# Attention of a transformer layer: score tiles of four heads by 32 queries, and values streaming past the chances

## The chip, the cores and the metric

One core of a Trainium2 chip runs the program. The metric is device time in microseconds, the median of the runs. Besides a run's time there is one profiled execution, from which all rows below come.

## The reference

The input x is four sequences of 512 tokens by 1024, and each has a context of 64 rows. Layer norm, cross attention and a residual come first, then layer norm, a quantised feed-forward network and a second residual.

```python
H, KV, HD = (16, 4, 96)                       # 16 query heads in 4 groups, 96 wide
hidden = concatenate([context, latents], axis=1)     # 64 + 512 = 576 keys
q = latents @ Wq.T;  k = hidden @ Wk.T;  v = hidden @ Wv.T
scores = einsum('bkgqd,bksd->bkgqs', q, k) * scale
attn = softmax(scores, axis=-1)
out = einsum('bkgqs,bksd->bkgqd', attn, v)
x = x + out @ Wo.T
```

The feed-forward part rounds its inputs and weights to 8 bit steps and computes `qlinear(silu(gate) * up, w_down)`.

## The kernel before, in words

The kernel runs the attention of the four sequences one after the other, and the feed-forward network after it. A **step** is one head of one sequence, so 64 steps, and two more to finish. In step s TensorE computes the scores of head s, multiplies the chances (the softmax's results) of head s - 2 with the values, and does side work that stands in the table `SIDE` (L82): Q, K and V are projections, O00 to O37 are tiles of the out-projection (group, then half and token tile), G are gates of the feed-forward network, a minus means the sequence before, a and b are halves of a projection. What stands before the bar comes ahead of the value products, what stands behind it comes after them. `step_order` (L147) spreads the four score tiles of the head over the step. Nearly every factor is split into a high and a low float16 part, and a product is three matmuls: high by high, high by low, low by high.

Each engine works through one list in order, made from times that `engine_events` (L364) gives to every piece of work. All transfers of the attention go through SyncE's queue, the turns of the chances too.

A head's way is this. `score_tile` (L1031): for each of four tiles of 128 queries, queries of one head are the weights and the 576 keys stream past, as 512 and 64 columns, three times; two PSUM buffers alternate, so a tile waits for the exponentials of the tile before last. `row_max` on VectorE, `chances` on ScalarE (the exponential with its sum), `invert` on VectorE, `chances_scaled` on GpSimd (divides by the sum, times 512), `chances_hi` on ScalarE and `chances_lo` on GpSimd (the two float16 parts, 2 x 576 columns in `p_nat`). `turn_p` (L814) then turns them by a DMA transpose into `pT`, keys on partitions. `pv_tile` (L1048) has the values as weights (128 keys by 96) and lets 512 queries of `pT` stream past: 14 matmuls, into one PSUM bank `ps_o`. `out_hi` on ScalarE and `out_lo` on VectorE split the result, 96 rows by 512, into `o2`, which the out-projection takes as weights.

Because 96 rows fill three quarters of the 128 partitions, the fourth head of a group is packed: its rows lie in the last 32 partitions of the other three heads' tiles. `move_q` brings its queries out by three small DMAs, and `move_o` puts its outputs back in, from `o3`. The heads of a group are taken in the order 0, 1, 3, 2 (`HEADS`), and a head's first score tile waits for that head's queries alone.

Of the kernel before, what the change touches and what calls it, by code (L numbers as in the profile page):

```python
# [28 lines left out]
P_UP = 2.0 ** 9  # L29
AREA = 186368  # L30
# [25 lines left out]
HIGH, LOW = 5.0, 5.9  # L56
NF = 4
NN = 4
PB = 9
STEPS = H + 2  # L60
HEADS = (0, 1, 3, 2)
# [16 lines left out]
def out_units(kv):  # L78
# [45 lines left out]
def side_work(s):  # L124

    ahead, rest = [side_items(s // H, part) for part in SIDE[s].split("|")]
    values = [("PV", *divmod(s - 2, H), t) for t in range(ST)] if 2 <= s < B * H + 2 else []
    return ahead, values, rest
# [10 lines left out]
def cost(o):  # L139
    if o[0] == "PV":  # L140
        return (3 if o[3] < TT else 2) * 0.217
# [160 lines left out]
LAND, LATE, KEPT, TURN = 6.0, 5.0, 8.0, 6.4  # L302
# [61 lines left out]
def engine_events():  # L364
# [3 lines left out]
    for o in (o for step in ORDER for o in step):  # L368
        t = END[o]
        if o[0] == "S":  # L370
            b, j, k = o[1:]
            dve.append((t + -0.62, "max", b, j, k))
            dve.append((t + 2.0, "invert", b, j, k))
            act += [(t + 1.4, "exp", b, j, k), (t + HIGH, "high", b, j, k)]
            pool += [(t + 2.4, "scaled", b, j, k), (t + LOW, "low", b, j, k)]
            free = END["PV", *divmod(b * H + j - 2, H), TT] + 0.3 if b * H + j >= 2 else 0.0
            sp.append((max(t + TURN, free), "turn_p", b, j, k))
        elif o[0] == "PV" and o[3] == TT:
# [3 lines left out]
            if HEADS[j % G] == G - 1:  # L382
                sp.append((t + 0.78, "move_o", b, j // G))
        elif o[0] == "X" and o[3] == parts(o[2]) - 1:
# [6 lines left out]
            else:  # L391
                act.append((t + 0.1, "evac", b, u))
                dve.append((t + 2.2, "evac", b, u))
# [152 lines left out]
def attention_phase(nc, ctx, x, ctxT, wqT, wkT, wvT, woT, w_gu, w_dn, x2, wq_c, wo_c, gu_q, dn_q, kept,  # L546
# [102 lines left out]
    def head(b, j):  # L649

        return b * H + j
# [1303 lines left out]
```

## Time and profile before

| | before |
|---|---|
| median of 3 runs | 1550.12 us (1545.04 to 1554.08) |
| profiled execution, its own time | 1544.2 us |
| its span, first to last instruction | 1542.4 us |
| granted TensorE clock, mean | 0.994 |
| busy: PE / PEld / DVE / ACT / POOL | 1487.8 / 752.8 / 1098.9 / 636.8 / 649.7 us |

PE is TensorE's matmul side, PEld its loading of weights, DVE is VectorE, ACT ScalarE, POOL GpSimd, SPq SyncE's queue. Durations of matmuls are modelled and overlap, so the distance between two starts says what a matmul costs the stream. A share of DMA above 1 means that packets of a DMA engine overlap. In rows of a timeline the two numbers are the start and the duration in us; in brackets stands the idle time before, and what ended it.

### The profile page before, as it was taken

How to read it: one execution, taken by the hardware profiler on the slowest of the kernel's cores; microseconds unless marked ns; L12 is line 12 of the kernel's file. 1: busy time of each engine (PE TensorE's matmuls, PEld its weight loads, DVE VectorE, ACT ScalarE, POOL GpSimd, SP SyncE). 2: the span in 40 equal slices, each digit the busy share in tenths (PEclk: the TensorE clock that was granted, in tenths of full speed). 3: DMA queues.
4: the chain of work that ended last, by engine and by line, in shares of the span. 5: the costliest groups of instructions: out<-in, count | busy, mean ns of one | idle time of the engine just before them, and what ended most of it. 6: DMA issues, size and time to landing. Idle time of an engine off the chain costs nothing.

```text
span 1542.4 us, 23732 instructions
## 1 busy us (share of the span) xinstructions
PE 1487.8 (96%) x8007; PEld 752.8 (49%) x8007; DVE 1098.9 (71%) x2017; ACT 636.8 (41%) x1166; POOL 649.7 (42%) x843
## 2 busy tenths in 40 slices
PE   6999989999999999999999999978899999999999
PEld 3545445554444655444465544434444444444444
DVE  6345764666587456768566776763799999999996
ACT  4356554555456554555555555651111111111111
POOL 3178785555578545558755565671000000000000
PEclk9999999999999999999999999999999999999999
DMA  9199999889999985999989999997953333234233
GB/s 273 58 260 229 277 252 194 192 183 237 295 278 231 210 179 132 246 299 250 255 162 221 248 275 277 232 209 215 320 135 86 104 87 99 80 87 112 71 75 100
DMA packets 487663, 297.87 MB, mean 193 GB/s; under 512 B 405853, under 2 KB 444305, under 8 KB 486417
## 3 DMA queue, kind: packets, MB, share of 16 engines
q1 hardware_dynamic: 487569, 296.68, 77.8%
q8 instruction: 52, 0.85, 0.2%
q14 instruction: 42, 0.34, 0.1%
HBM read 143.13 MB, written 46.69 MB: 123 GB/s over the span
## 4 chain that ended last, share of the span: by engine, by line
PE 83%; SPq 7%; DMA 4%; DVE 3%; issue 1%; POOL 1%; ACT 1%; DVEq 0%; ACTq 0%
PE ps_s L1621 18%; PE ps_g L948 12%; PE ps_g L949 12%; PE ps_g L950 12%; PE ps_g L1666 9%; PE ps_s L1045 9%; SPq L819 4%; PE ps_o L1061 4%; PE ps_o L1062 4%; PE ps_o L1064 3%; DMA pT<-p_nat 2%; PE ps_s L1046 1%; SPq L799 1%; PE ps_g L1653 1%; DMA dn_q<-w_t 1%
## 5 line engine op out<-in xcount | busy, mean ns | idle before, releaser
L926 POOL TENSOR_TENSOR p_nat<-p_f,p_nat 128x512 f16<-128x512 f32 x256 | 304.4, 1189 | 106.0 <-ACT p_nat L1162 105.8
L921 POOL TENSOR_SCALAR p_f<-p_f,small 128x576 f32<-128x576 f32 x256 | 208.8, 816 | 286.8 <-DVE small L1284 286.0
L1279 DVE TENSOR_REDUCE small<-ps_s 128x1 f32<-128x576 f32 x256 | 192.2, 751 | 181.1 <-PE ps_s L1046 180.3
L1151 ACT ACTIVATE p_f<-ps_s,small 128x576 f32<-128x576 f32 x256 | 187.9, 734 | 161.6 <-DVE small L1279 157.8
L1162 ACT ACTIVATE p_nat<-p_f 128x576 f16<-128x576 f32 x256 | 173.3, 677 | 146.8 <-POOL p_f L921 80.3
L1621 PE MATMUL ps_s<-w_gu_sb,xT 128*128 128x512 bf16 (+1 forms) x1152 | 226.5, 357 | 5.7 <-DVE g_sb L1758 4.1
L1045 PE MATMUL ps_s<-k,q 96*128 96x512 f16 x768 | 223.5, 380 | 8.0 <-ACT p_f L1151 5.2
L1691 ACT ACTIVATE g_sb<-g_sb,sx 128x512 f32<-128x512 f32 (+1 forms) x128 | 74.5, 582 | 370.8 <-DVE g_sb L1758 328.4
L1606 POOL TENSOR_TENSOR rstd<-var_eps,minus_half 128x1 f32<-128x1 f32 x16 | 8.8, 547 | 419.9 <-DVE var_eps L1713 419.9
L1621 PEld LDWEIGHTS ps_s<-w_gu_sb,xT 128*128 128x128 bf16 x1152 | 112.3, 98 | 117.4 <-DVE g_sb L1758 8.8
L948 PE MATMUL ps_g<-xnT,wq 128*128 128x512 f16 x384 | 146.2, 381 | 3.3 <-DVE wq L1222 2.0
L948 PE MATMUL ps_g<-wo,o 128*128 128x512 f16 x384 | 145.7, 379 | 3.5 <-DVE x_acc L1347 1.9
L1046 PE MATMUL ps_s<-k,q 96*128 96x64 f16 x768 | 147.6, 192 | 0.0
L949 PE MATMUL ps_g<-xnT,wq 128*128 128x512 f16 x384 | 145.9, 380 | 0.0
L950 PE MATMUL ps_g<-xnT,wq 128*128 128x512 f16 x384 | 145.8, 380 | 0.0
L950 PE MATMUL ps_g<-wo,o 128*128 128x512 f16 x384 | 145.4, 379 | 0.0
L949 PE MATMUL ps_g<-wo,o 128*128 128x512 f16 x384 | 145.4, 379 | 0.0
L1061 PE MATMUL ps_o<-pT,v_lo 128*96 128x512 f16 x320 | 125.3, 391 | 16.1 <-DMA pT<-p_nat 14.3
L1666 PE MATMUL ps_g<-w_dn_sb,hT 128*128 128x512 bf16 x616 | 135.4, 379 | 0.9 <-issue 0.9
L1062 PE MATMUL ps_o<-pT,v_hi 128*96 128x512 f16 x320 | 123.6, 386 | 0.0
L1045 PEld LDWEIGHTS ps_s<-k,q 96*128 96x128 f16 x768 | 74.6, 97 | 99.3 <-issue 6.1
L1284 DVE RECIPROCAL small<-small 128x1 f32<-128x1 f32 x256 | 39.6, 155 | 96.7 <-ACT p_f L1151 95.8
(124 smaller groups left out, 2490.2 us busy)
## 6 DMA issues: line engine op xcount, KB each, us to landing
w_in<-w_gu SPq DMA_DIRECT2D x40, 512.0 KB, 4.7
wq<-wq_c SPq DMA_DIRECT2D x36, 512.0 KB, 5.1
wo<-wo_c SPq DMA_DIRECT2D x24, 768.0 KB, 5.7
gu_q<-w_t SPq DMA_DIRECT2D x44, 256.0 KB, 4.6
w_in<-w_dn SPq DMA_DIRECT2D x8, 1376.0 KB, 7.0
x_ln<-x SPq DMA_DIRECT2D x17, 512.0 KB, 3.5
x_acc<-x SPq DMA_DIRECT2D x4, 2048.0 KB, 8.9
x<-x_acc SPq DMA_DIRECT2D x8, 1024.0 KB, 8.6
```

The source lines that it names most:

```text
L921: nc.gpsimd.tensor_scalar(f, f, inv_sum[:, j % 2, t:t + 1], P_UP, ALU.mult, ALU.mult).then_inc(p_scaled, 1)
L926: nc.gpsimd.tensor_tensor(h[:, S + C:2 * S], f[:, 0:T], h[:, 0:T], ALU.subtract)
L948: nc.tensor.matmul(o, l_hi, r_hi, start=(first and i == 0), stop=False)
L949: nc.tensor.matmul(o, l_hi, r_lo, start=False, stop=False)
L950: mm = nc.tensor.matmul(o, l_lo, r_hi, start=False, stop=(last and i == len(pairs) - 1))
L1045: nc.tensor.matmul(o[:, 0:T], l, k2[0:HD, hl, kv, 0:T], start=(i == 0), stop=(i == 2))
L1061: nc.tensor.matmul(o, v_lo[:, row, kv, :], p[:, t, :], start=(t == 0), stop=False)
L1062: mm = nc.tensor.matmul(o, v_hi[:, row, kv, :], p[:, t, :], start=False, stop=(t == TT))
L1151: nc.scalar.activation(p_f[:, tile(b, j, t) % NF, :], scores(t), ACT.Exp, bias=neg_max[:, j % 2, t:t + 1], accum_out=sums[:, j % 2, t:t + ...
L1279: nc.vector.tensor_reduce(neg_max[:, j % 2, t:t + 1], scores(t), AX.X, ALU.max, negate=True).then_inc(mx_done, 1)
L1621: mm = nc.tensor.matmul(ps_gu[n % NR][:, 0:nb * 32], x[:, k, :], w[:, n0:n0 + nb, k * 32:(k + 1) * 32], start=(k == 0), stop=(k == KD - 1))
L1666: mm = nc.tensor.matmul(ps_d[h][:], hT[:, c, :], w_dn[:, c // KC, 16 * h:16 * h + 16, c % KC * 32:(c % KC + 1) * 32], start=(c == 0), stop ...
```

## The change

Score tiles are cut another way. The four tiles of a step no longer hold 128 neighbouring queries of one head each: the weights are every 16th query of all four heads of the group (4 x 32), so step j of a group covers a quarter of the queries for all four heads. The first tile of a group thus needs the queries of all four heads. Partition and token correspond differently, so `x_acc` is loaded and stored with four neighbouring tokens on a partition.

The softmax is no longer divided before the value product. 512 comes into the exponential by its logarithm, which VectorE adds to the negated maximum; the sums are inverted once a step; GpSimd's scaling is gone. In the value product the chances are the weights, and 96 value columns stream past; each query tile waits for its own turn. The outputs, 128 rows by 96 for each of four tiles, are divided by their sums as they leave PSUM, and VectorE turns them in 32 by 32 blocks into `o2`. `move_o` and `o3` are gone. Out-projection tile t of a group needs step t of the group alone. The table `SIDE` and the times for the lists are changed with this.

```diff
-HIGH, LOW = 5.0, 5.9
+HIGH, LOW = 2.5, 3.4
+NI = 3
-HEADS = (0, 1, 3, 2)
 SIDE = (
-    "L20 L21 |", "Q10 |", "Q11 |", "Q12 |", "Q20 |", "Q21 |", "Q22 O00 |", "O01 | O02 O03 O04",
+    "L20 L21 |", "Q10 |", "Q11 Q12a |", "Q12b |", "Q20 |", "Q21 |", "Q22 O00 |", "O01 | O02 O03 O04",
...
-    "-O35 | -O36 -O37", "Q21a | Q21b Q22", "O00 | O01 O02 O03", "Q30a | Q30b O04", "O05 | O06 O07 Q31", "Q32 O10 |",
-    "O11 O12 O13 |", "O14 O15 |", "O16 O17 |", "O20 |", "O21 |",
-    "| -T -O22 -O23 -O24 -O25", "-O26 G0 G1 G2 | -O27 G3 -O30 -O31 -O32 -O33 -O34 -O35 -O36 -O37",
+    "-O34 | -O35 -O36 -O37", "Q21a | Q21b Q22", "O00 | O01 O02 O03", "Q30a | Q30b O04", "O05 | O06 Q31", "Q32 | O07",
+    "O10 | O11 O12", "O13 | O14 O15", "O16 O17 | O20", "O21 | O22 O23", "O24 | O25 O26",
+    "-O27 | -T -O30 -O31", "G0 G1 -O32 | -O34 -O35 G2 G3 -O36 -O33 -O37",
 )
...
-LAND, LATE, KEPT, TURN = 6.0, 5.0, 8.0, 6.4
+LAND, LATE, KEPT, TURN = 6.0, 5.0, 8.0, 4.2
...
+    def queries(j, t, half):
+        kv, first = j // G, j % G + G * t
+        return q2[0:HD, kv % 2, half, :, :].rearrange("p g (i s) -> p s (g i)", s=4 * TT)[:, first, :]
+    def out_part(t, half):
+        return o_nat[:, half, :, t, :]
+    def out_sum(t):
+        return ps_o[:, t * HD:(t + 1) * HD]
+    def out_sums(t):
+        return out_sum(t).rearrange("p (c i) -> p c i", c=QC)
...
         def turn_p(b, j, t):
-            if t == 0 and head(b, j) >= 2:
-                sp.wait_ge(pv_done, head(b, j) - 1)
+            if head(b, j) >= 2:
+                sp.wait_ge(pv_done, tile(b, j, t) - 2 * TT + 1)
...
-        def chances_scaled(b, j, t):
-            f = p_f[:, tile(b, j, t) % NF, :]
-            pool.wait_ge(inv_done, tile(b, j, t) + 1)
-            nc.gpsimd.tensor_scalar(f, f, inv_sum[:, j % 2, t:t + 1], P_UP, ALU.mult, ALU.mult).then_inc(p_scaled, 1)
...
         def score_tile(b, j, t):
-            kv, g = group_of(j)
-            if t == 0:
-                queries_ready(pe, b, kv, g)
+            kv = j // G
+            if j % G == 0 and t == 0:
+                pe.wait_ge(q_moved, (b * KV + kv + 1) * QC * EV)
...
-            qs = slice(t * P, (t + 1) * P)
-            qh, ql = q2[0:HD, kv % 2, 0, g, qs], q2[0:HD, kv % 2, 1, g, qs]
+            qh, ql = queries(j, t, 0), queries(j, t, 1)
...
         def pv_tile(b, j, t):
...
-                for i in range(TT):
-                    pe.wait_ge(p_turned[i], (head(b, j) + 1) * EV)
-            o = ps_o[0:HD, :]
-            p = pT[:, j % 2, :, :]
-            row = t if t < TT else TT + b % 2
-            nc.tensor.matmul(o, v_lo[:, row, kv, :], p[:, t, :], start=(t == 0), stop=False)
-            mm = nc.tensor.matmul(o, v_hi[:, row, kv, :], p[:, t, :], start=False, stop=(t == TT))
-            if t < TT:
-                nc.tensor.matmul(o, v_hi[:, t, kv, :], p[:, ST + t, :], start=False, stop=False)
-            else:
-                mm.then_inc(pv_done, 1)
+            pe.wait_ge(p_turned[t], (head(b, j) + 1) * EV)
+            p = pT[:, j % 2, :, t * P:(t + 1) * P]
+            for m in range(ST):
+                row = m if m < TT else TT + b % 2
+                nc.tensor.matmul(out_sum(t), p[:, m, :], v_lo[:, row, kv, :], start=(m == 0), stop=False)
+                nc.tensor.matmul(out_sum(t), p[:, m, :], v_hi[:, row, kv, :], start=False, stop=False)
+            for m in range(TT):
+                mm = nc.tensor.matmul(out_sum(t), p[:, ST + m, :], v_hi[:, m, kv, :], start=False, stop=(m == TT - 1))
+            mm.then_inc(pv_done, 1)
...
         def out_hi(b, j):
...
-            nc.scalar.activation(out_rows(j)[0], ps_o[0:HD, :], ACT.Copy, scale=1.0 / P_UP).then_inc(o_hi_s, 1)
+            for t in range(TT):
+                ins = nc.scalar.activation(out_part(t, 0), out_sums(t), ACT.Copy, scale=inverse(b, j, t))
+            ins.then_inc(o_hi_s, 1)
...
         def row_max(b, j, t):
...
+            nc.vector.tensor_reduce(top, scores(t), AX.X, ALU.max, negate=True).then_inc(mx_raw, 1)
+            dve.wait_ge(mx_raw, n + 1)
+            nc.vector.tensor_scalar(top, top, LOG_P_UP, None, ALU.add).then_inc(mx_done, 1)
+        def invert(b, j):
+            n = head(b, j) % NI
+            dve.wait_ge(p_done, tile(b, j, TT - 1) + 1)
+            nc.vector.reciprocal(inv_sum[:, n, :], sums[:, n, :]).then_inc(inv_done, 1)
         def out_lo(b, j):
...
+            for t in range(TT):
+                ins = nc.vector.scalar_tensor_tensor(out_part(t, 1), out_sums(t), inverse(b, j, t), out_part(t, 0),
+                                                     ALU.mult, ALU.subtract)
+            ins.then_inc(o_lo_s, 1)
+        def turn_o(b, j):
+            kv, t = divmod(j, G)
+            dve.wait_ge(o_lo_s, head(b, j) + 1)
...
+            nc.vector.transpose(o2[:, kv % 2, t, :, :].rearrange("p c (i k) -> p c k i", k=TT),
+                                o_nat[:].rearrange("p h c k i -> p (h c) k i")).then_inc(o_turned, 1)
```

## Rows read from the trace of the kernel before

**Rows 1.** The page: span, and busy time (share of the span) and instructions.

```profile
span 1542.4 us, 23732 instructions
PE 1487.8 (96%) x8007; PEld 752.8 (49%) x8007; DVE 1098.9 (71%) x2017; ACT 636.8 (41%) x1166; POOL 649.7 (42%) x843
```

**Rows 2.** The page: the chain that ended last, by engine.

```profile
PE 83%; SPq 7%; DMA 4%; DVE 3%; issue 1%; POOL 1%; ACT 1%; DVEq 0%; ACTq 0%
```

**Rows 3.** Stretches: length, busy PE PEld DVE ACT POOL, granted clock, DMA share, GB/s.

```profile
28.00:1045.00 1017.00, 986.44 (x5524) 507.89 (x5522) 653.67 (x1162) 545.81 (x1016) 626.36 (x806) 0.99 0.94 226
...
700.00:750.00 50.00, 48.38 (x261) 23.68 (x260) 39.20 (x73) 29.89 (x56) 41.39 (x52) 1.00 1.10 247
...
1000.00:1050.00 50.00, 35.52 (x174) 16.54 (x175) 27.84 (x53) 23.77 (x50) 35.35 (x48) 0.91 1.00 221
```

**Rows 4.** Timeline, matmuls and weight loads of a score tile and of value products.

```profile
600.46 0.19 PE L1046 MATMUL ps_s<-k,q 96*128 96x64 f16 x1
600.47 0.10 PEld L1045 LDWEIGHTS ps_s<-k,q 96*128 96x128 f16 x1
600.49 0.38 PE L1045 MATMUL ps_s<-k,q 96*128 96x512 f16 x1
...
600.71 0.19 PE L1046 MATMUL ps_s<-k,q 96*128 96x64 f16 x1
...
601.56 0.12 PEld L1061 LDWEIGHTS ps_o<-pT,v_lo 128*96 128x96 f16 x1 [0.73 <-DVE v_lo L1259]
...
601.60 0.12 PEld L1062 LDWEIGHTS ps_o<-pT,v_hi 128*96 128x96 f16 x1
```

**Rows 5.** Timeline, twelve matmuls of the last down-projection, merged.

```profile
1537.28 1.47 PE L1653 MATMUL ps_g<-w_dn_sb,w_first 128*128 128x256 bf16 x12
```

**Rows 6.** Groups of PE by line and shape: count, busy us and mean ns, idle before.

```profile
L1045 PE MATMUL ps_s<-k,q 96*128 96x512 f16 x768 | 223.5, 380 | 8.0 <-ACT p_f L1151 5.2 <-DVE q L1269 2.7
...
L1061 PE MATMUL ps_o<-pT,v_lo 128*96 128x512 f16 x320 | 125.3, 391 | 16.1 <-DMA pT<-p_nat 14.3 <-DVE o L1289 1.4 <-DVE v_lo L1259 0.4
...
L1064 PE MATMUL ps_o<-pT,v_hi 128*96 128x512 f16 x256 | 99.1, 387 | 0.0
```

**Rows 7.** Groups of GpSimd, VectorE and ScalarE by line and shape.

```profile
L921 POOL TENSOR_SCALAR p_f<-p_f,small 128x576 f32<-128x576 f32 x256 | 208.8, 816 | 286.8 <-DVE small L1284 286.0
...
L1334 DVE STREAM_TRANSPOSE w_t<-w_int 128x1024 bf16<-128x1024 bf16 x40 | 49.4, 1234 | 0.3 <-issue 0.3
...
L1289 DVE SCALAR_TENSOR_TENSOR o<-ps_o,o 96x512 f16<-96x512 f32 x64 | 43.2, 675 | 38.5 <-ACT o L1171 38.4
L1284 DVE RECIPROCAL small<-small 128x1 f32<-128x1 f32 x256 | 39.6, 155 | 96.7 <-ACT p_f L1151 95.8
...
L1771 DVE TENSOR_TENSOR g_sb<-ps_s,s_gu 128x176 f32<-128x176 f32 x64 | 21.2, 331 | 0.0
...
L1312 DVE TENSOR_SCALAR s_w<-small 128x1 f32<-128x1 f32 x48 | 7.4, 154 | 1.7
...
L1171 ACT ACTIVATE o<-ps_o 96x512 f16<-96x512 f32 x64 | 37.6, 588 | 83.3 <-PE ps_o L1062 83.3
...
L1126 ACT ACTIVATE s_row<-ps_g 52x128 f32<-52x128 f32 x1 | 0.3, 258 | 0.0
```

**Rows 8.** Waits: who waited for whom, us in total, times, longest.

```profile
PE ps_o L1061 <- DMA pT<-p_nat: 14.3, 5, 6.5
...
SPq L818 <- POOL p_nat L927: 103.1, 59, 10.7
```

**Rows 9.** DMA issues: the queries of the fourth head, KB, us to landing.

```profile
q<-q SPq DMA_DIRECT2D x48, 64.0 KB, 3.1
```

**Rows 10.** Timeline of PE, end of the attention.

```profile
1045.96 0.63 PE L1061 MATMUL ps_o<-pT,v_lo 128*96 128x512 f16 x1 [6.54 <-DMA pT<-p_nat]
...
1068.93 0.38 PE L1062 MATMUL ps_o<-pT,v_hi 128*96 128x512 f16 x1
...
1089.92 1.25 PE L1621 MATMUL ps_s<-w_gu_sb,xT 128*128 128x512 bf16 x5 [1.40 <-DVE g_sb L1758]
```

More of the change, by code:

```diff
@@ L1 @@
+import math
 from contextlib import ExitStack
@@ L29 @@
 P_UP = 2.0 ** 9
+LOG_P_UP = math.log(P_UP)
 AREA = 186368
@@ L126, in side_work @@
     ahead, rest = [side_items(s // H, part) for part in SIDE[s].split("|")]
-    values = [("PV", *divmod(s - 2, H), t) for t in range(ST)] if 2 <= s < B * H + 2 else []
+    values = [("PV", *divmod(s - 2, H), t) for t in range(TT)] if 2 <= s < B * H + 2 else []
     return ahead, values, rest
@@ L140, in cost @@
     if o[0] == "PV":
-        return (3 if o[3] < TT else 2) * 0.217
+        return (3 * TT + 2) * 0.0425
     if o[0] == "G":
@@ L406, in engine_events @@
     e, last = START[B], B - 1
-    values = END["PV", last, H - 1, TT]
+    values = END["PV", last, H - 1, TT - 1]
     sp += [(e - 68.0, "ln_tile", 0), (e - 47.0, "x_transpose", 0), (e - 42.0, "ln_tile", 1), (values + 4.0, "x_transpose", 1),
@@ L433 @@
 ACT_ORDER, DVE_ORDER, POOL_ORDER, SP_ORDER = engine_events()
+HEAD_STEPS = [(what, a[0] * H + a[1]) for _, what, *a in DVE_ORDER if what in ("invert", "out_lo")]
+assert all(HEAD_STEPS.index(("out_lo", h)) < HEAD_STEPS.index(("invert", h + NI)) for h in range(B * H - NI))
 def splits_before(n, slot):
@@ L561, in attention_phase @@
     var_eps, rstd = small[:, 8:12], small[:, 12:16]
-    sums, inv_sum, neg_max = [small[:, a:a + 8].rearrange("p (j t) -> p j t", j=2) for a in (16, 24, 32)]
-    w_amax, w_inv = small[:, 40:42], small[:, 42:43]
+    sums, inv_sum = [small[:, a:a + NI * TT].rearrange("p (j t) -> p j t", j=NI) for a in (16, 28)]
+    neg_max = small[:, 40:48].rearrange("p (j t) -> p j t", j=2)
+    w_amax, w_inv = small[:, 48:50], small[:, 50:51]
     ps_g, ps_s = kept.ps_g, kept.ps_s
@@ L719, in turned_to @@
         return (0, CUT) if wide(k) else ((k % 2) * D, D)
-    def queries_ready(eng, b, kv, g):
-        src = None if b == 0 and kv == 0 else (b - 1 if kv == 0 else b)
-        if g == G - 1:
-            eng.wait_ge(q_moved, (head(b, 0) // G + kv + 1) * QC * EV)
-        else:
-            evacuated(eng, (src, ("Q", kv, g)))
     def sync(sp):
@@ L833, in move_k @@
                 sp.dma_start(k2[32 * c:32 * c + 32, :, G - 1, :], k2[HD:P, :, c, :]).then_inc(k_moved, EV)
-        def move_o(b, kv):
-            sp.wait_ge(o_lo_s, head(b, kv * G + HEADS.index(G - 1)) + 1)
-            for c in range(QC):
-                sp.dma_start(o2[HD:P, kv % 2, :, c, :], o3[32 * c:32 * c + 32, :, :]).then_inc(o_moved, EV)
         def store_x(b, h):
@@ L1010, in out_proj @@
             b, (_, kv, t, h) = use
-            if t == 0 and h == 0:
-                pe.wait_ge(o_lo_s, head(b, (kv + 1) * G))
-                pe.wait_ge(o_moved, (b * KV + kv + 1) * QC * EV)
+            if h == 0:
+                pe.wait_ge(o_turned, head(b, kv * G + t) + 1)
             if t == 0:
@@ L1151, in chances @@
             nc.scalar.activation(p_f[:, tile(b, j, t) % NF, :], scores(t), ACT.Exp, bias=neg_max[:, j % 2, t:t + 1],
-                                 accum_out=sums[:, j % 2, t:t + 1]).then_inc(p_done, 1)
+                                 accum_out=sums[:, head(b, j) % NI, t:t + 1]).then_inc(p_done, 1)
         def chances_hi(b, j, t):
-            act.wait_ge(p_scaled, tile(b, j, t) + 1)
+            act.wait_ge(p_done, tile(b, j, t) + 1)
             if head(b, j):
@@ L1932 @@
             for kv in range(KV)]
+    out_rows = [[kv * G * HD + g * HD + 32 * c + i for c in range(QC) for g in range(G) for i in range(32)]
+                for kv in range(KV)]
     chunked = lambda w: w.reshape(KD, P, -1).transpose(1, 0, 2).reshape(P, -1)
@@ L1939 @@
         "wvT": chunked(f("L0_xattn_Wv").T),
-        "woT": _np.stack([wo[:, r].T.reshape(QC, P, 2, D // 2).transpose(1, 2, 0, 3).reshape(P, QC * D) for r in rows]),
+        "woT": _np.stack([w.T.reshape(QC, P, 2, D // 2).transpose(1, 2, 0, 3).reshape(P, QC * D)
+                         for w in (wo[:, r] for r in out_rows)]),
     }
```

83 lines of the change are left out of this document (35 added, 48 removed), and 10 rows, old and new, of the table SIDE.

## The prediction

> **What bounds the kernel now.** I read the page first. TensorE (PE) is busy 1487.8 of 1542.4 us, 96% [rows 1], and the chain that ended last runs through PE for 83% of the span, with 7% in the transfer queue (SPq) and 4% in DMA [rows 2]. A change is therefore worth what it takes out of PE's own stream, as long as nothing else becomes late. A busy matmul on that page can be a pipelined one, so the second view is the busy time by stretch: from 28 to 1045 us, which is the attention, PE stands idle for 1017 - 986.4 = 30.6 us, and 14.5 of these lie in the last 50 us alone (35.52 busy of 50, granted clock 0.91 where every other stretch I read has 1.00 or nearly) [rows 3]. The reader is to see there too that DMA is close to full (share 0.94, and 1.10 from 700 to 750) and VectorE is not (654 of 1017, but 39.2 of 50 at its densest). The third view is the timeline of PE, read by starts, not by durations: from one start to the next is what a matmul costs the stream. A 512 column one costs 0.22 us (600.49 to 600.71) and a 64 column one 0.03 (600.46 to 600.49), and within these 0.03 a new set of weights was loaded too (600.47) [rows 4]. Twelve matmuls of 256 columns fill 1.47 us [rows 5]; less the tail by which a recorded matmul outlasts its step (0.38 - 0.22 [rows 4]) that is (1.47 - 0.16)/12 = 0.109 each. All three are columns at 2.4 GHz plus about 2.4 ns: 215.7, 109 and 29 ns.
>
> **The change part by part.**
>
> *The value products.* Before, a head has 14 matmuls of 512 columns with values as weights: 320 + 320 + 256 = 896 over 64 heads (L1062 has the count of L1061) [rows 6]. After, the chances are the weights, and 96 value columns stream: 14 per query tile, 56 per head, 3584 in all, each 96/2.4 + 2.4 = 42.4 ns if the law above holds. Per head 14 x 0.2157 = 3.02 us becomes 56 x 0.0424 = 2.37; times 64, 193.3 us becomes 152.0: **-41.3 us**, all of it on the path. The new thing is that load and matmul alternate every 42 ns for a long run. The trace shows a pair in 29 ns, but alone between long ones, and a sustained run only at 109 ns a pair [rows 4, 5]. Those are the bounds: at 29 ns the stream would be 56 x 0.029 = 1.62 us a head (-89 us; excluded, as 96 columns take 40 ns at 2.4 GHz), at 109 it would be 6.1 us (+197). I take 42.4, nearest to the row with the narrow matmul. The 128 column load that it needs is the kind that fitted into 0.03.
>
> The Trainium skill, "TensorE: Matmul & The Clock Gate", section "Back-to-back issue gap", speaks against this: it gives a sustained stream of load and matmul pairs about 81 ns at 128 columns and about 131 ns at 512. The second figure does not agree with this trace, where 512 columns take 216 ns; the first no row here tests. By it a head's value products would be an estimated 4.5 us and the time some 97 us longer than before, in place of 41 shorter.
>
> *Score tiles.* The tile counts stay (256 tiles of six matmuls, 768 of them 512 wide [rows 6]). Only the weights are new: 128 query columns picked at a step of 16 elements. A load of the fast kind hides under the 64 column matmul. The row of another kind is the 96 column load of L1061: the next load starts 0.04 us after it (601.56, 601.60), against 0.02 to 0.03 for 128 columns [rows 4]. If the strided load went at that slower pace, 128 columns would take 128/96 x 0.042 = 0.056, 0.027 more than the 64 column matmul hides; two of the three 512 column loads of a tile follow such a matmul, 512 in all: +14 us. The bounds are 0 and +14; I take 0, as count and type of the weights are those of the fast row. The same page, section "Weight-path perf modes", says that the fast load holds for 128 weights that are not FP32, packed or strided; no run here shows the strided one, and it moves my chance for +14 down, not the sum.
>
> *Softmax chain.* GpSimd loses 256 scalings of 0.816 us; VectorE loses 192 of 256 reciprocals (0.155) and gains 256 small additions of 512's logarithm (0.154, as L1312), each behind its own maximum [rows 7]. From score to turned chances a tile loses 0.82 + 0.16 and gains about 0.2: some 0.8 us sooner. PE's value products then wait for one query tile's turn, not for four. PE waited 14.3 us in 5 places for those turns, the longest 6.5 [rows 8]; the queue itself waited 103 us for the chances' low parts, which is slack in it. Of the waits outside the last 50 us I take half: **-3 us** (bounds 0 and -7.8, 14.3 less the longest).
>
> *Leaving PSUM.* ScalarE: four divisions of 128x96 for one of 96x512 (0.588). From that and 52x128 (0.258), 96 columns cost 0.23, so 0.92: +0.33 x 64 = 21 us on an engine that is busy 41% of the span [rows 1]. VectorE: four subtractions of 96 columns (0.25 each, from 0.331 for 176 and 0.675 for 512) for one of 0.675: +0.33 x 64 = +21; one turn of 768 columns in 32 by 32 blocks, between 768/1024 x 1.234 = 0.93 and 1.234: 0.96 x 64 = +61 [rows 7]. With +39 additions and -30 reciprocals VectorE gains 91 us, 1.4 us a head, and goes to 75% of the shorter attention, and to some 87% where it was 39.2 of 50 [rows 3]. Behind the turn wait the next maxima, and PE's score tile after next waits for these. Hidden where a score tile comes every 4 us (1017/256); where VectorE is dense it costs something: bounds 0 and +10, taken **+3**. The sums of the next head wait until the old ones are read; that is some 2.5 us after the last product, and at least a projection half lies between. 48 moves of the fourth head's output leave the queue, cost nothing on PE, and give DMA some room.
>
> *Queries.* Now the first score tile of a group needs all its queries, moved ones too. The order brings the last of them two steps ahead, except in the first sequence before group 1: the second half of Q12 stands at the head of step 3, and about 4.7 us of work (three score tiles, the value products) lies behind it. Eviction (about 0.59 + 0.68, by the 96x512 rows [rows 7]), three issues and a landing of 3.1 [rows 9] need about 7: **+3** (0 to 6).
>
> *The tail.* Out-projections of 1.95 us move from the last two steps into steps 57 to 63, which PE sat out in part. Before, the second last head's products wait 6.54 us at 1045.96, the last products start at 1068.93, and the gate that waits for VectorE's first reading starts at 1089.92 with 1.40 idle, 20.8 us after [rows 10]. After, five out-projections (9 x 0.2157 = 1.94 each) and two gate groups, about 12.7 us, are left behind the last products, in place of nine and one, 19, so that chain will show as some 8 us of idle; but the 14.5 idle us of the last attention stretch, and the half clock that they brought, should mostly go: -16 (that idle time and a little of the clock) + 7 = **-9** (0 to -15).
>
> **The sum.** The profiled execution took 1544.2 us: 1544.2 - 41.3 - 3 + 3 + 3 - 9 = 1496.9. The median of the runs shown is 1550.1, 6 us above the profiled one, so I state **1498**. Its own range is 1480 to 1512.
>
> **Rivals.**
> *Narrow pairs don't stream* (the slower end). If a load can't start until the matmul ahead is through, a pair costs load and matmul in sequence, 42 + 27 = 69 ns, which is also the middle of the 29 and 109 that rows show. A head then takes 3.87 us, +54 in place of -41: 1544.2 + 54 - 6 = 1592. It decides from 54 ns a pair on (3.02/56). For it: no sustained narrow run is in the trace. Against: the 0.03 us with a load inside. The page's 81 ns would end near 1636. Chance 0.13.
> *The strided load is slow.* +14: 1512. For: no strided weights in the trace. Against: the pace of the fast row depends on nothing that the trace shows to change. Chance 0.14.
> *DMA or VectorE becomes the bound.* DMA share 0.94 over attention and 1.10 at its densest; shortened by 5% and with the moves gone it would be 0.98. If half the gain in attention is lost to late turns and dense VectorE, 1497 + 25 = 1522. For: the queue's 7% of the chain. Against: its 103 us of waiting. Chance 0.15.
> *Forecast*: 0.58.
>
> **How the numbers follow.** Two of ten may fall outside: 0.13 of the slow pairs and a little below. The range is 1478 to 1545, with the upper end at the case where both smaller rivals come together. What a measurement can tell from no change is about 0.5%, 7.8 us. Faster by more: nearly all of the forecast, nine tenths of the strided and eight tenths of the bound case, 0.57 + 0.12 + 0.11, less a little for what I don't see: 0.77. Within: 0.08. Slower: the pairs and a few mishaps, 0.15.
>
> **What would show it.** Starts of neighbouring value products 42 ns apart (69 or more: the first rival). The 64 column score matmul still 0.03 from the next one (0.06: the second). PE's idle time from 28 us to the end of attention under 25 us, with the granted clock near 1.00 in the last stretch; if it is above 40, the third rival. A wait of some 3 us at the fifth head's first score tile, and some 8 us of idle before the first gate after the last out-projection. The turn near 0.96 us. The forecast is wrong if PE's stream is not shorter by about 41 us, whatever the end time says.

## The result, and the profile after

The changed kernel takes **1578.19 us** (median of 4 runs, 1570.9 to 1587.82) against 1549.82 for the kernel before it on the same chip: ratio **1.0188, 95% interval 1.0124 to 1.0251**. It is slower; the forecast was 1498, and the measured time lies above the range. The profiled execution took 1570.9 us, with a span of 1569.2. Its page, span and busy time:

```profile
span 1569.2 us, 29324 instructions
PE 1478.7 (94%) x10695; PEld 860.7 (55%) x10695; DVE 1244.9 (79%) x2337; ACT 675.8 (43%) x1358; POOL 446.0 (28%) x587
```

Against [rows 1] VectorE has gained 146 us and GpSimd lost 204. The same page, the chain that ended last:

```profile
PE 63%; SPq 13%; DVE 11%; DMA 6%; issue 4%; ACT 2%; POOL 2%; DVEq 0%; ACTq 0%
```

PE had 83% of it [rows 2]. A fifth of the span has moved from PE to the transfer queue, VectorE and DMA. The stretches (length, busy PE PEld DVE ACT POOL, granted clock, DMA share, GB/s):

```profile
28.00:1060.00 1032.00, 972.43 (x7987) 607.69 (x7985) 777.80 (x1438) 571.54 (x1174) 412.30 (x537) 0.98 0.92 217
1010.00:1060.00 50.00, 45.97 (x424) 29.20 (x425) 43.96 (x83) 30.68 (x67) 23.34 (x33) 0.97 1.05 253
```

PE stands idle for 1032 - 972.4 = 59.6 us, where it was 30.6 [rows 3]; the prediction had named 40 as the mark of its third rival, in which DMA or VectorE becomes the bound. PE's waits, the longest groups (us in total, times, longest):

```profile
PE ps_s L1034 <- ACT p_f L1139: 22.6, 20, 4.0
PE ps_s L1034 <- DMA q<-q: 13.5, 5, 5.7
PE ps_g L939 <- DVE xnT L1233: 12.8, 1, 12.8
PE ps_g L939 <- DMA xnT<-xh: 11.0, 3, 4.5
PE ps_o L1050 <- DVE v_lo L1248: 5.7, 3, 2.7
PE ps_g L939 <- DVE x_acc L1348: 5.0, 2, 4.3
```

The wait for turned chances [rows 8] is gone. In its place score tiles wait for exponentials, and for moved queries; projections wait for the next sequence's turned tokens.

**The account closes.** If each PE step, from one matmul's start to the next, is given its columns at 2.4 GHz plus 2.4 ns, as in the prediction, PE's stream is 1468.2 us before and 1426.9 after: -41.3. What steps take beyond that is 58.8 before and 126.1 after: +67.3. The first step starts 0.8 later. Together -41.3 + 67.3 + 0.8 = 26.8, which is the difference of the spans. The -41.3 is the law's and not a measurement; that the value products follow it is shown by their starts below. So 67 us that were not forecast covered the gain: some 23 lie between score matmuls (the weight loads, below), some 36 are the growth of PE's waits (17.4 exponentials, 13.5 moved queries, 11.0 tokens, 5.3 values, and smaller ones, less 14.3 for the turns). The other 8 may be the clock (0.98 where [rows 3] has 0.99, over some 1000 us); no run separates them.

The value products in the timeline of PE (start us, duration us):

```profile
1076.07 0.21 PE L1051 MATMUL ps_o<-v_hi,pT 128*128 128x96 f16 x1
1076.11 0.21 PE L1050 MATMUL ps_o<-v_lo,pT 128*128 128x96 f16 x1
1076.15 0.21 PE L1051 MATMUL ps_o<-v_hi,pT 128*128 128x96 f16 x1
1076.19 0.21 PE L1050 MATMUL ps_o<-v_lo,pT 128*128 128x96 f16 x1
1076.24 0.21 PE L1051 MATMUL ps_o<-v_hi,pT 128*128 128x96 f16 x1
```

Neighbours start 42 ns apart, each with a load of 128 weights of its own (98 ns by its record, started ahead). The Trainium skill, "TensorE: Matmul & The Clock Gate", section "Back-to-back issue gap", gives a sustained stream of such pairs about 81 ns at 128 columns; by it, as the prediction worked out, a head's products would take an estimated 4.5 us. They take 56 x 0.042 = 2.4, and the trace decides. Summed over the whole trace from start to start, idle times left out, the value products took 201.9 us before and take 156.5 now, 45 less. A score tile in the same trace:

```profile
601.13 0.38 PE L1034 MATMUL ps_s<-k,q 96*128 96x512 f16 x1
...
601.35 0.19 PE L1035 MATMUL ps_s<-k,q 96*128 96x64 f16 x1
601.35 0.14 PEld L1034 LDWEIGHTS ps_s<-k,q 96*128 96x128 f16 x1
601.38 0.41 PE L1034 MATMUL ps_s<-k,q 96*128 96x512 f16 x1
601.39 0.17 PEld L1035 LDWEIGHTS ps_s<-k,q 96*128 96x128 f16 x1
601.63 0.19 PE L1035 MATMUL ps_s<-k,q 96*128 96x64 f16 x1
601.63 0.14 PEld L1034 LDWEIGHTS ps_s<-k,q 96*128 96x128 f16 x1
601.66 0.42 PE L1034 MATMUL ps_s<-k,q 96*128 96x512 f16 x1
```

The matmul after the 64 column one (601.63) still starts 0.03 later, as before. But from the second pair on the step from 512 to 64 columns is 0.25 (601.38 to 601.63) where [rows 4] has 0.22. The loads take 0.14 and 0.17 where they took 0.10. How they hold the stream up these rows do not show, as the records of two loads overlap (601.35 to 601.49, 601.39 to 601.56); that they do is shown below, where the long step goes with the long loads. Groups by line (busy us, mean ns):

```profile
L1035 PEld LDWEIGHTS ps_s<-k,q 96*128 96x128 f16 x768 | 124.6, 162 | 9.5 <-issue 0.5
...
L1290 DVE STREAM_TRANSPOSE o<-o_nat 128x768 f16<-128x768 f16 x64 | 122.4, 1912 | 1.5
...
L1159 ACT ACTIVATE o_nat<-ps_o,small 128x96 f16<-128x96 f32 x256 | 66.0, 340 | 72.1 <-PE ps_o L1053 43.9 <-issue 28.3
L1281 DVE SCALAR_TENSOR_TENSOR o_nat<-ps_o,small,o_nat 128x96 f16<-128x96 f32 x256 | 63.0, 309 | 30.1 <-ACT o_nat L1159 30.0
...
L1271 DVE TENSOR_SCALAR small<-small 128x1 f32<-128x1 f32 x256 | 39.4, 154 | 8.8
```

The turn takes twice the 0.96 us that the prediction took, and half as much again as its upper bound of 1.234 [rows 7]; the outputs on leaving PSUM cost 0.34 and 0.31 each for 0.23 and 0.25.

### The profile page after: what moved, and what is told of

Its sections match the earlier page's. It is cut to its first block, busy times and chain, and to the rows that moved or that the text cites. A ratio compares the mean times of both kernels' runs of the same rounds, so it can differ in the third digit from the quotient of the medians.

```text
span 1569.2 us, 29324 instructions
## 1 busy us (share of the span) xinstructions
PE 1478.7 (94%) x10695; PEld 860.7 (55%) x10695; DVE 1244.9 (79%) x2337; ACT 675.8 (43%) x1358; POOL 446.0 (28%) x587
## 4 chain that ended last, share of the span: by engine, by line
PE 63%; SPq 13%; DVE 11%; DMA 6%; issue 4%; ACT 2%; POOL 2%; DVEq 0%; ACTq 0%
PE ps_s L1622 17%; PE ps_g L1667 9%; PE ps_g L939 8%; PE ps_g L940 8%; PE ps_g L941 8%; SPq L822 7%; PE ps_s L1034 6%; SPq L802 2%; PE ps_o L1050 2%; PE ps_o L1051 2%; DVE small L1269 2%; DVE o L1290 2%; PE ps_o L1053 1%; DVE w_t L1335 1%; DMA xnT<-xh 1%
## 5 line engine op out<-in xcount | busy, mean ns | idle before, releaser
L1034 PE MATMUL ps_s<-k,q 96*128 96x512 f16 x768 | 247.1, 412 | 36.2 <-ACT p_f L1139 22.6
L1034 PEld LDWEIGHTS ps_s<-k,q 96*128 96x128 f16 x768 | 110.7, 144 | 104.7 <-ACT p_f L1139 31.0
L939 PE MATMUL ps_g<-xnT,wq 128*128 128x512 f16 x384 | 148.7, 387 | 13.8 <-DMA xnT<-xh 11.0
L939 PE MATMUL ps_g<-wo,o 128*128 128x512 f16 x384 | 147.9, 385 | 6.9 <-DVE x_acc L1348 5.0
L940 PE MATMUL ps_g<-xnT,wq 128*128 128x512 f16 x384 | 148.1, 386 | 0.0
L941 PE MATMUL ps_g<-xnT,wq 128*128 128x512 f16 x384 | 148.0, 386 | 0.0
L941 PE MATMUL ps_g<-wo,o 128*128 128x512 f16 x384 | 148.0, 386 | 0.0
L940 PE MATMUL ps_g<-wo,o 128*128 128x512 f16 x384 | 147.8, 385 | 0.0
L1050 PE MATMUL ps_o<-v_lo,pT 128*128 128x96 f16 x1280 | 141.5, 207 | 5.7 <-DVE v_lo L1248 5.7
L1051 PE MATMUL ps_o<-v_hi,pT 128*128 128x96 f16 x1280 | 141.1, 207 | 0.0
L1035 PEld LDWEIGHTS ps_s<-k,q 96*128 96x128 f16 x768 | 124.6, 162 | 9.5 <-issue 0.5
L1290 DVE STREAM_TRANSPOSE o<-o_nat 128x768 f16<-128x768 f16 x64 | 122.4, 1912 | 1.5
```

The lines of the kernel that those rows point to most:

```text
L939: nc.tensor.matmul(o, l_hi, r_hi, start=(first and i == 0), stop=False)
L940: nc.tensor.matmul(o, l_hi, r_lo, start=False, stop=False)
L941: mm = nc.tensor.matmul(o, l_lo, r_hi, start=False, stop=(last and i == len(pairs) - 1))
L1034: nc.tensor.matmul(o[:, 0:T], l, k2[0:HD, hl, kv, 0:T], start=(i == 0), stop=(i == 2))
L1035: mm = nc.tensor.matmul(o[:, T:S], l, k2[0:HD, hl, kv, T:S], start=(i == 0), stop=(i == 2))
L1050: nc.tensor.matmul(out_sum(t), p[:, m, :], v_lo[:, row, kv, :], start=(m == 0), stop=False)
```

## The experiments

Theories at the start: (A) the slow weight loads are time of their own; (B) they come mostly out of waits that would be there anyway; (C) the slow turn of outputs makes VectorE late; (D) a score tile that needs all four heads' queries waits for the moved ones; (E) transfers are late, and every wait is one of theirs; (F) the shorter times in the lists (2.5, 3.4, 4.2) put instructions ahead of their data in engines that work in order. The texts put on record before the first four runs use letters of their own: A there says that the slow operation costs time of its own, B that PE would wait anyway, C another reason for the slow turn. All differences below are between ratios to the kernel before, times 1550. Runs that leave out work, or store rows under other tokens, say so in their texts.

**The two slow operations, each by itself.** Weights of one head's neighbouring queries; then the turn with its target contiguous.

```diff
-        kv, first = j // G, j % G + G * t
-        return q2[0:HD, kv % 2, half, :, :].rearrange("p g (i s) -> p s (g i)", s=4 * TT)[:, first, :]
+        kv, g = j // G, j % G
+        return q2[0:HD, kv % 2, half, g, t * P:(t + 1) * P]
```

> The changed kernel, but the weights of a score tile are 128 neighbouring queries of one head in place of every 16th query of four heads; everything else, waits too, stays (so the rows no longer belong to the tokens they are stored as). Theory A (the strided load costs the stream some 35 ns at each 512 column score matmul, 23 us in all, and late VectorE work costs the rest): the step from a 512 column score matmul to its 64 column one falls from 251 back to 216 ns, and the time falls by 15 to 23 us. Rival B (the load is only a symptom: PE would wait anyway for exponentials, so what the load loses is idle time): the step falls to 216 ns, but the time falls by less than 8 us. A third possibility, that the long step comes from streaming 96 rows after 128: the step stays at 251.

```diff
-            nc.vector.transpose(o2[:, kv % 2, t, :, :].rearrange("p c (i k) -> p c k i", k=TT),
+            nc.vector.transpose(o2[:, kv % 2, t, :, :].rearrange("p c (k i) -> p c k i", k=TT),
```

> The changed kernel, but the turn of the outputs writes its 768 columns in the order in which it produces them (tile after tile, neighbouring columns), not at a step of four (so columns of a block of 128 stand in another order than the tokens). Theory A: the turn falls from 1.91 to about 0.96 us, VectorE is 61 us less busy, score tiles wait less for the exponentials behind VectorE's maxima, and the time falls by 15 to 30 us. Rival B (waits come from the moved queries and from the longer chain maximum, addition, exponential, not from VectorE's load): the turn gets shorter but the time falls by less than 8 us. Rival C (the turn is slow because of its float16 blocks of 32, not because of its steps): the turn stays near 1.9 and the time does not change.

Measured: 1572.91 (1.0142, 1.0106 to 1.0178) and 1570.76 (1.0132, 1.0102 to 1.0161). The groups show that each edit did what it says; first the loads of the one, then the turn of the other:

```profile
L1035 PEld LDWEIGHTS ps_s<-k,q 96*128 96x128 f16 x768 | 75.6, 98 | 15.9 <-issue 0.6
```

```profile
L1290 DVE STREAM_TRANSPOSE o<-o_nat 128x768 f16<-128x768 f16 x64 | 62.4, 975 | 1.5
```

The loads are back at 98 ns and the step at 0.216, some 21 us less between score matmuls; the time fell by some 7. PE's wait for exponentials grew from 22.6 to 30.1, as B says. VectorE lost some 55 us of busy time; the time fell by 9. Both differences are no larger than the interval of the changed kernel itself, so the 7 alone does not exclude the 15 to 23 of A; the next run does.

**Both mended, with the same output.** Queries are stored so that a tile's weights stand at a step of 4, and the tokens follow the contiguous turn. This is "the repaired kernel" below.

```diff
+        return q2[0:HD, j // G % 2, half, :, :].rearrange("p a b -> p (a b)")[:, t * 512 + j % G:t * 512 + 512:G]
...
+            nc.vector.transpose(o2[:, kv % 2, t, :, :].rearrange("p c (k i) -> p c k i", k=TT),
...
```

> Both repaired so that rows and tokens agree again: queries lie as (tile, head, 32 x 4 tokens) in their buffer, so that weights are picked at a step of 4 elements and not 16, and the turn writes neighbouring columns. Theory A with a load whose pace depends on the step: step near 216 ns, and together with the shorter turn the time falls by 30 to 50 us, to 1530 to 1550. If every step above one element is slow: the step stays near 250 ns and the time falls only as much as with the turn alone. Rival B: less than 15 us.

The control puts the step of 4 into the kernel before:

```diff
-            qs = slice(t * P, (t + 1) * P)
+            qs = slice(t, T, TT)
```

> The kernel before with one part of the change: a score tile's 128 queries of a head are picked at a step of 4 elements (tokens are then stored in another order). Theory A, if any step is slow: the 512 to 64 step rises from 216 to about 250 ns and the time rises by 15 to 23 us. If only the step of 16 is slow: nothing changes (within 5 us). Rival B (in the changed kernel the load only fills idle time): here PE has hardly any idle time, so if the load is slow at all it must show in full.

Measured: 1565.41 (1.0094, 1.0068 to 1.012), and 1552.51 for the control (1.0011, 0.9992 to 1.0029). Loads at a step of 4 take 113 and 118 ns, and the step on PE goes from 216 to 221 ns. Of 29 us the two slow operations account for about 15 in all, at most some 25 with both intervals, where A had 30 to 50. PE's stream is now 41 us shorter than before with next to no load in the way, and the kernel still is 15 us slower.

**Who is late.** The repaired kernel with score tiles of one head, each waiting for its own head's queries (D); with light reloads of weights (E), and the same in the kernel before as a control; with the old list times (F).

```diff
-        return q2[0:HD, j // G % 2, half, :, :].rearrange("p a b -> p (a b)")[:, t * 512 + j % G:t * 512 + 512:G]
+        g = HEADS[j % G]
+        return q2[0:HD, j // G % 2, half, t, g * P:(g + 1) * P]
...
-            if j % G == 0 and t == 0:
-                pe.wait_ge(q_moved, (b * KV + kv + 1) * QC * EV)
+            if t == 0:
...
+                if g == G - 1:
+                    pe.wait_ge(q_moved, (b * KV + kv + 1) * QC * EV)
...
```

> Base: the repaired kernel (queries at a step of 4, turn to neighbouring columns; 1565.4 us). Here score tiles go back to one head by 128 queries, heads in the order 0, 1, 3, 2, and each head waits for its own queries alone, so the group's first tile no longer waits for the moved ones (rows are then stored under other tokens). Theory D (the new dependency on the moved queries costs 13.8 us of direct waits, and clock and lateness behind them): the waits of score matmuls on the moves disappear and the time falls by 14 to 25 us. Theory E (every transfer is late because the one queue and the DMA engines are full in stretches; take one wait away and the next takes its place): the time falls by less than 7 us. Theory F (the order lists are wrong): less than 7 as well.

```diff
-            sp.dma_start(wq2[:, slot, :, :], wq_c[kv, c]).then_inc(wq_in[slot], EV)
+            sp.dma_start(wq2[:, slot, :, 0:P], wq_c[kv, c][:, :, 0:P]).then_inc(wq_in[slot], EV)
...
-            sp.dma_start(wo2[:, h, :, :], wo_c[kv, h]).then_inc(wo_in[h], EV)
+            sp.dma_start(wo2[:, h, :, 0:P], wo_c[kv, h][:, :, 0:P]).then_inc(wo_in[h], EV)
```

> The repaired kernel (1565.4 us), but the reloads of cached query and output weights carry an eighth of their bytes (the rest of the weights stays from earlier, so the numbers are not the layer's). 36 x 512 KB and 24 x 768 KB become 64 and 96 KB, an eighth of all bytes moved go. Theory E: PE's waits on moved queries, turned tokens and exponentials shrink together by 15 us or more, and the time falls by 20 to 40 us. Theories D and F: these waits hang on order and dependency, the time falls by less than 10 us.

> The control: the kernel before with the same eighth of the reloads (numbers not the layer's). PE waited 30.6 us in its attention, 14.3 for turns. Theory E: it gains less than the repaired kernel does, 5 to 12 us, as its PE was nearly always busy. If it gains as much as the repaired one (20 us or more), full DMA is a cost of both kernels and does not explain the difference.

```diff
-HIGH, LOW = 2.5, 3.4
+HIGH, LOW = 5.0, 5.9
...
-LAND, LATE, KEPT, TURN = 6.0, 5.0, 8.0, 4.2
+LAND, LATE, KEPT, TURN = 6.0, 5.0, 8.0, 6.4
```

> The repaired kernel (1565.4 us) with the list times of before for the float16 parts and the turns of chances (5.0, 5.9 and 6.4 us behind a score tile in place of 2.5, 3.4 and 4.2). Theory F (the turns now stand too early in the queue's list, so that other transfers queue behind a turn whose data are not ready: the queue's 129 us of waits on chances): these waits shrink, those on turned tokens and moved queries too, and the time falls by 10 to 25 us. Theories D and E: the value products wait longer for their turns, and the time is the same or up to 10 us longer.

Measured: by head 1550.24 (1.0005, 0.9991 to 1.002), -14; light loads 1527.69 (0.9858, 0.9842 to 0.9875), **-37**, and in the kernel before 1536.33 (0.9915, 0.9898 to 0.9932), **-13**; old times 1556.8 (1.0057, 1.0039 to 1.0074), -6. Each theory gets something (F less than the 10 to 25 it expected), and light transfers by far the most, three times what they bring the kernel before. With light loads the repaired kernel is the faster of the two, by 9 us. Light loads touch no wait directly, yet these fall (same columns as above; PE in the run with light loads):

```profile
PE ps_s L1036 <- ACT p_f L1142: 16.8, 12, 3.4
...
PE ps_s L1036 <- DMA q<-q: 9.1, 3, 5.0
PE ps_g L941 <- DMA xnT<-xh: 6.6, 2, 5.4
```

In the repaired kernel these were 23.9, 13.8 and 11.8. That the first is a wait on ScalarE's exponentials does not make ScalarE the cause: it works in order, and had stood 58.2 us in all before it could write `p_nat` again, until a turn of chances had landed, which light loads cut to 33.8. But this wait is not new. In the kernel before it is 66.2 us, and 28.9 with light loads, and there PE waits for exponentials for 5.2 us alone. So turns landed late before as well; what is new is that PE comes to wait behind them.

The old list times show one way in which that happens. Set against the repaired kernel, PE waits less for exponentials (13.3 for 23.9) and waits for turned chances again (none before them):

```profile
PE ps_s L1036 <- ACT p_f L1142: 13.3, 11, 2.1
...
PE ps_o L1052 <- DMA pT<-p_nat: 10.4, 5, 3.0
```

So the shorter list times had moved waits from the turns to the exponentials more than they took any away. By head, in turn, the row of moved queries is gone (13.8) and that of exponentials grows to 33.6.

**Separate causes, or one?** D and F together; the same with light loads; and the largest single wait of the run with old times (10.8 us at 109 us) attacked in the order of the first sequence.

```diff
-    "L20 L21 |", "Q10 |", "Q11 Q12a |", "Q12b |", "Q20 |", "Q21 |", "Q22 O00 |", "O01 | O02 O03 O04",
+    "L20 L21 |", "Q10 |", "Q11 Q12a | Q12b", "|", "Q20 |", "Q21 |", "Q22 O00 |", "O01 | O02 O03 O04",
```

> The repaired kernel with both edits that helped it: score tiles of one head by 128 queries that wait for their own head's queries only, and the list times of the kernel before (5.0, 5.9, 6.4). As in the run by head, the output's rows stand under other tokens. Theory of separate causes (the dependency on moved queries and the order of ScalarE's, GpSimd's and the queue's lists each cost their own waits): -15.2 and -8.6 add up, 1565.4 - 23.8 = 1541.6, ratio 0.995. Rival, one cause (a queue and DMA that are behind; whichever edit relieves them first takes the gain of the other): no better than the better of the two, 1549 to 1551, ratio 1.000.

> The same, and the reloads of query and output weights bring an eighth of their bytes (the rest of those weights is left as it was, so the output differs). If lateness of DMA is all that stands between the kernel and the forecast, this comes to 1541.6 - 38 = 1504 or below, near the 1498 that was forecast. If light loads took away the same waits as the two other edits, it stays where light loads alone brought it, 1515 to 1528. If VectorE (about 77% busy) is a bound of its own, waits for exponentials behind VectorE stay and the time is above 1515 too, with the score tiles' waits on ScalarE still the longest row.

> The repaired kernel with the old list times, and in the first sequence the second half of Q12 placed at the end of the step that has its first half, a step sooner. In the run with the old list times PE waited 11.0 us at 109 us before the first score tile of group 1. If that wait is time of its own: -8 to -11, 1546 to 1549. Rival: the time before that score tile is only given back at the next wait on the queue or on the turned tokens of the first block (as 18 of 23 us of slow loads were): -0 to -3, 1554 to 1557.

Measured: 1551.1 (1.0021, 0.9998 to 1.0044), 1513.05 (0.9783, 0.976 to 0.9807) and 1555.92 (1.0056, 1.0034 to 1.0078). The two edits do not add up; by head alone was as good. With light loads both come to 1513.05, between what their text expects of late transfers alone (1504) and of a bound in VectorE (above 1515). Moving Q12b earlier gave nothing, but it did not remove the wait either: 9.3 us are still idle there, at 107 us. The queue shows why:

```profile
105.79 7.00 SPq L824 DMA_TRANSPOSE pT<-p_nat  x2
112.84 1.92 SPq L831 DMA_DIRECT2D q<-q  x3
```

The three moves stand in the queue's list behind two turns whose issues hold it for 7.0 us. Here the queue's order, and not the place of the projection, sets the wait. In the run of both edits:

```profile
PE ps_s L1043 <- ACT p_f L1149: 24.3, 14, 4.1
PE ps_o L1059 <- DMA pT<-p_nat: 12.9, 6, 3.7
```

The waits for moved queries are gone, and the wait for turned chances, which the change had removed, is back at 12.9, as with the old times alone.

**VectorE or the transfers.** The repaired kernel with VectorE's new work cut; that together with everything light; the kernel before with more work on VectorE; and the repaired kernel, old times, without the logarithm.

```diff
-            nc.vector.tensor_reduce(top, scores(t), AX.X, ALU.max, negate=True).then_inc(mx_raw, 1)
-            dve.wait_ge(mx_raw, n + 1)
-            nc.vector.tensor_scalar(top, top, LOG_P_UP, None, ALU.add).then_inc(mx_done, 1)
+            nc.vector.tensor_reduce(top, scores(t), AX.X, ALU.max, negate=True).then_inc(mx_done, 1)
...
-            for t in range(TT):
+            for t in range(TT if head(b, j) < 2 * G else 1):
...
+            m = 2 * QC if head(b, j) < 2 * G else QC
...
```

> The repaired kernel with VectorE's new work cut, which leaves part of the computation out: no logarithm is added to the maxima (39 us), from the ninth head on only one of four subtractions for the output's low part (41 us) and half of the turn (27 us). VectorE's busy time goes from about 1185 to 1078 us, under that of the kernel before (1099); the transfers stay. Theory of transfers (the queue and DMA alone make it late): -5 or less, above 1558. Theory of VectorE (its work of this change, in its one order of instructions, makes maxima, splits and turns late): most of the 38 us between this kernel and the forecast at the first stretches, under 1535. Both together: 1540 to 1555.

> By head, with the old list times, light reloads of query and output weights, and VectorE's new work cut as in the run beside it. With light reloads alone these two edits of the list gave 1513. If VectorE is what is left of the waits (15.2 us behind exponentials), 1495 to 1502, at the forecast of 1498. If the rest is the tail, the first tokens and the clock, nothing that VectorE does: 1508 to 1513.

```diff
...
+            for i in range(2):
+                nc.vector.scalar_tensor_tensor(lo, ps_o[0:HD, :], 1.0 / P_UP, hi, ALU.mult, ALU.subtract).then_inc(
+                    again, 1)
+                dve.wait_ge(again, 2 * head(b, j) + i + 1)
```

> Control: the kernel before, with its subtraction for the output's low part done three times (64 x 2 x 0.675 = 86 us more on VectorE, in the place where the change put most of its own). Theory of VectorE: the kernel before gets slower by 20 us or more, 1568 and above. Theory of transfers: its VectorE has room for it, within 5 us of 1548.

> The repaired kernel with the old list times and without the logarithm of 512 on the maxima (the chances are not scaled up before they are split). It takes 39 us off VectorE and 0.15 us, and a semaphore, off the way from each maximum to its exponential. Theory of VectorE: -10 or more, under 1547. Theory of transfers: -0 to -4, 1553 to 1557.

Measured: light VectorE 1552.8 (1.0018, 1.0004 to 1.0033), -12, between the two theories; everything light 1506.75 (0.972, 0.9685 to 0.9755); the kernel before with heavy VectorE 1556.19 (1.0046, 1.0024 to 1.0068), +7; without the logarithm 1552.09 (1.0015, 1.0003 to 1.0026), -6 against old times alone. The last two fall between the two theories as well. The busy time of the light one (page):

```profile
PE 1463.4 (94%) x10695; PEld 816.6 (53%) x10695; DVE 1093.0 (70%) x1913; ACT 674.0 (43%) x1358; POOL 445.9 (29%) x587
```

Some 97 us less on VectorE bring 12, and 79 us more on it cost the kernel before 7: about a tenth of the work, whichever way. VectorE has its part but isn't the bound. What is left with a light VectorE is seen in its stretch of the attention and, below, in that of the run with everything light:

```profile
28.00:1045.00 1017.00, 960.39 (x8051) 567.63 (x8050) 637.93 (x1042) 572.08 (x1180) 412.03 (x538) 0.98 0.94 221
```

```profile
28.00:1020.00 992.00, 962.04 (x8250) 559.00 (x8249) 654.73 (x1072) 567.92 (x1206) 426.95 (x554) 0.99 0.89 199
```

With the transfers as they are, DMA stands at 0.94, where it stood in [rows 3], and PE is idle for 57 us; with light ones at 0.89, and PE idles for 30 of 992. The queue itself may have a part in it. The issues of one line (min/median/max, ns), the turns of chances in the kernel before and in the changed one:

```profile
L819 SPq DMA_TRANSPOSE pT<-p_nat x256: 1242/1432/7802, 73.1 to 1056.6; - x128
L822 SPq DMA_TRANSPOSE pT<-p_nat x256: 1242/1482/6197, 70.7 to 1090.5; - x128
```

and in the run with light loads:

```profile
L824 SPq DMA_TRANSPOSE pT<-p_nat x256: 1242/1364/5232, 70.3 to 1044.3; - x128
```

An issue holds the one queue until it is through: in these traces no two issues of the queue overlap. All 256 hold it for 490 us in the kernel before, 505 in the changed one, 514 in the repaired one and 465 with light loads; while one takes 6 us, a move of queries behind it isn't even issued. So the queue was held nearly as long before the change. It can be what waits are passed on by, but its load is not what the change added.

No version that computes the whole output beats the kernel before; the nearest, without the logarithm, is 1.0015.

## Why the prediction was wrong

*What bounds the kernel* (failed). "A change is therefore worth what it takes out of PE's own stream, as long as nothing else becomes late." PE was 97% busy in attention and DMA 94%. The prediction saw both, and put the loss from late transfers in its sum at nothing: its terms for waits outside the tail are -3, +3 and +3, and PE's waits grew by some 36. As its third rival says, DMA would have had to run at about 0.98 in the shortened attention, and no run with these transfers shows more than 0.95 over that stretch. That rival had a chance of 0.15, and its sign came. Its price, half of the gain, was mis-sized: the waits took nearly all of it, and with the slow loads the kernel became 27 us slower.

A full DMA does not explain all of this. DMA's busy time is 0.94 x 1017 = 956 us before and 0.92 x 1032 = 949 after; by an estimate from these, 949 us at a share of 0.95 would fit into 999, 18 us less than before. That would take half of the gain, and not make the kernel slower. The rest I take to be slack that the change used up: edits that move not a byte less give back 15 us (the two slow operations), 14 (by head), 12 (light VectorE) and 6 (old list times), and by head and the old times together gave no more than by head alone. What is shown is that late transfers cost the changed kernel more than the kernel before (37 us and 13 with the same light loads); which dependency took how much of the slack stays open.

*Value products*: -41.3 forecast, -45 from start to start, at 42 ns a pair. The first rival is out.

*Score tiles* (failed): 0 taken, bound +14, measured 23.0 of PE's stream. The bound and the sign looked at the step from the 64 column matmul to the next one, which stayed at 0.03; the loss lay in the step ahead of it. It falls on the second and third pair of nearly every tile, and on the first of 45 of 256 tiles. In time it was about 7, by the run with packed weights, since waits absorbed the rest. The Trainium skill, "TensorE: Matmul & The Clock Gate", section "Weight-path perf modes", has the fast load hold for 128 weights, packed or strided; here the load's time depends on the step: 98, 113 to 118 and 144 to 162 ns at steps of 1, 4 and 16 elements.

*Softmax chain* (right on its own wait, wrong on the next): turns of chances no longer hold PE, 14.3 to nothing, but exponentials do, 5.2 to 22.6. In the repaired kernel with the old list times the turns hold PE for 10.4 again, so the first was in good part the lists' doing and not that of the shorter chain.

*Leaving PSUM* (failed in size): the turn 1.91 us for 0.96, since its target at a step was priced by a row with a contiguous one; VectorE +146 for +91. By the experiments the slow turn is worth some 9 us, and cutting 97 us of what is left 12 more, where +3 was taken with +10 as bound.

*Queries* (mis-sized): +3 for one place; it came at five, 13.5 us. The first one, at the fifth head, is 4.87 us long. By head the repaired kernel gains 14.

*The tail*: after the last products (1099.05) the first gate with a wait starts at 1115.46, with 1.40 idle and not 8:

```profile
1099.05 0.33 PE L1053 MATMUL ps_o<-v_hi,pT 128*128 128x96 f16 x4
1101.26 0.39 PE L939 MATMUL ps_g<-wo,o 128*128 128x512 f16 x1 [1.88 <-DMA wo<-wo_c]
...
1115.46 7.74 PE L1622 MATMUL ps_s<-w_gu_sb,xT 128*128 128x512 bf16 x40 [1.40 <-DVE g_sb L1759]
```

From start to start that is 16.4 us, for 1089.92 - 1068.93 = 21.0 in [rows 10]: -5, where the prediction had left this distance as it was. The last stretch of the attention, as far ahead of the last products as the one in [rows 3]:

```profile
1030.00:1080.00 50.00, 44.23 (x406) 27.75 (x404) 44.27 (x87) 27.99 (x63) 22.10 (x30) 0.97 1.06 247
```

PE is idle for 5.8 us of it, where it was 14.5. The two together are some -13 where -9 was forecast: right in direction, and put together differently. The clock is 0.97 where it was 0.91, better as forecast, but not 1.00.

With transfers and VectorE light and each head by itself the kernel comes to 1506.75, inside its own range of 1480 to 1512. That is not the forecast come true, as the kernel before gains from light loads too (0.9915). Like against like, each head by itself with the old times is some 20 us faster under light loads (0.9783); VectorE's cut brings it to 30 (0.972), but the kernel before has no such run. So with light transfers some 20 of the 41 us come out, 30 at most, and what holds the rest is not shown. What also remains open is how the transfers' 37 us divide between the bytes on DMA and the time that issues hold the one queue; no run changed one without the other.

## What to carry to other kernels

Where PE and DMA are both over 90% busy in the same stretch, compute the share that the second would need in the shortened stretch before taking a gain on the first; where no trace shows that share, as here, put the loss into the sum. Don't price removed waits by their rows: here the 21 us that packed weights freed between score matmuls came out as some 7, and PE waited 7.5 us longer for exponentials. An experiment that relieves one resource needs its twin in the kernel before (light loads -13 there, -37 here); without it, neither a wait nor a long issue tells whether the change caused it or only ran into it. An operand at a step is a new operation, to be priced from rows with steps on the same side.

## Of the hardware, not expected

Weight loads of 96x128 f16 take 98 ns at a step of 1 element, 113 to 118 at 4, 144 to 162 at 16. VectorE's turn of 128x768 f16 in 32 by 32 blocks takes 1912 ns when its target stands at a step of 4 elements, and 975 when it is contiguous. Matmuls of 96 columns with a new set of 128 weights each run at 42 ns a pair, sustained. Issuing a transfer that turns chances holds the queue for 1.24 us at least, and up to 6.2 in the changed kernel and 7.8 in the kernel before; with an eighth of the reloads' bytes the median goes from 1.55 to 1.36.
